# Output projection moved behind the states in seven pairs of eight, the wait on k's squares and the second half of the weights' split re-ordered

## What was changed

In the turns with t = 1 to 7, `project_out` moves from ahead of `norms` to behind `states`; at t = 0 it stays. The wait for k's squares leaves `norms` (but for the first two pairs) and stands in the body, ahead of the other waits. On ScalarE the hi part of the weights' second half moves from the end of the turn before to behind q's hi part. On GpSimd the lo part of that half moves behind `ln_rstd_of` and `scale_gate`, which run only at t = 0; in the other turns its place among GpSimd's operations is the same.

```diff
@@ gpsimd, body
                     split_weights(u, 0)
-                    split_weights(u, 1)
                     if t == 0 and not last:
                         ln_rstd_of(b + 1)
                     if t == 0 and not first:
                         scale_gate(b - 1)
+                    split_weights(u, 1)
                     if u + 2 < PAIRS:
                         invert_norms(u + 2)
@@ tensor
             def norms(n):
+                if n < 2:
+                    pe.wait_ge(k_sq_ready, n + 1)
                 pe.wait_ge(q_sq_ready, n + 1)
-                pe.wait_ge(k_sq_ready, n + 1)
                 if some(n):
                     pe.wait_ge(norm_sq_ready, n)
@@ tensor, body
-                    if first and t == 3:
-                        pe.wait_ge(wo_hi_ready, 1)
-                        pe.wait_ge(wo_lo_ready, 1)
-                    if not (first and t < 3):
+                    if t == 0 and not first:
                         project_out(u - 3)
 
+                    if more:
+                        pe.wait_ge(k_sq_ready, n + 1)
...
                     states(u, half, pair, NP * b + (4 if t < 4 else 8))
 
+                    if first and t == 3:
+                        pe.wait_ge(wo_hi_ready, 1)
+                        pe.wait_ge(wo_lo_ready, 1)
+                    if t and not (first and t < 3):
+                        project_out(u - 3)
                     if more:
                         spread_norms(n)
@@ scalar
             copy_weights(0, 0)
-            copy_weights(0, 1)
...
                         scale_q(n)
+                    copy_weights(u, 1)
...
                         copy_weights(u + 1, 0)
-                        copy_weights(u + 1, 1)
```

## What the kernel has to compute

```python
def attention(X):                       # X is layernorm(x); 16 heads of 64
    q, k, v = heads(X @ Wq.T), heads(X @ Wk.T), heads(X @ Wv.T)
    q = q / max_n(norm(q[n]));  k = k / max_n(norm(k[n]))      # one scale for a head
    num = cumsum(v) + einsum(q, cumsum(k v^T))
    den = arange(1, n + 1) + einsum(q, cumsum(k))
    return (num / den) @ Wo.T + bo

g = silu(ffn(x));  result = x + attention(layernorm(x)) * g
```

## The kernel as it stood

| what | value |
|---|---|
| time, median of 3 runs | 991.52 us (990.35 to 992.27) |
| profiled execution | 990.34 us, span 988.5 us |
| PE busy | 935.3 us, 95% of the span |
| VectorE (DVE), ScalarE (ACT), GpSimd (POOL) busy | 828.3, 698.0, 630.7 us |
| granted clock of TensorE | 0.994 |
| one subtraction for the weights' lo part on GpSimd (L457) | 1160 ns, 256 times |
| both halves of `attend_own` in the chain of waits (L693, 24 products) | 0.83 us |
| idle time of PE at `spread_norms` put down to VectorE's norms (L642) | 7.1 us, 17 times |

### Profiler output for the unedited kernel

How to read it: one execution, slowest core, us unless ns; L and a number is a source line. 1 busy time by engine, 2 the same in 40 slices (tenths; PEclk the granted TensorE clock), 3 DMA queues, 4 the chain that set the end, 5 groups by cost and what they waited for, 6 DMA issues and landing times.

```text
span 988.5 us, 38487 instructions
## 1 busy us (share of the span) xinstructions
PE 935.3 (95%) x15063; PEld 585.0 (59%) x15063; DVE 828.3 (84%) x1949; ACT 698.0 (71%) x1348; POOL 630.7 (64%) x668
## 2 busy tenths in 40 slices
PE   4699999999999999999999999999999999999995
PEld 1356566566666666565665665666665666656663
DVE  6788988888888888888888898888888888898773
ACT  5577777767767677777767777777776777776772
POOL 6466756657666666766666576665766665675664
PEclk9999999999999999999999999999999999999998
DMA  4133353543535344452534434344353544434433
GB/s 141 21 64 78 69 109 64 85 86 69 106 62 106 68 84 85 74 104 60 98 78 74 98 63 108 65 85 89 71 97 68 105 69 83 88 70 93 65 80 65
DMA packets 288820, 80.20 MB, mean 81 GB/s; under 512 B 262016, under 2 KB 288256, under 8 KB 288640
## 3 DMA queue, kind: packets, MB, share of 16 engines
q1 hardware_dynamic: 288640, 77.73, 41.5%
HBM read 11.08 MB, written 4.19 MB: 15 GB/s over the span
## 4 chain that ended last, share of the span: by engine, by line
PE 55%; issue 14%; DVE 14%; POOL 13%; ACT 2%; DMA 1%; POOLq 0%; DVEq 0%; ACTq 0%
PE b_o L693 7%; POOL w_lo L457 7%; PE b_s L667 6%; PE b_n L636 5%; DVE b_n L1185 4%; PE b_s L584 4%; PE b_s L586 4%; PE b_s L585 4%; PE b_n L642 3%; DVE xn L1140 2%; PE b_o L686 2%; PE b_y L584 2%; POOL hid_lo L468 2%; PE b_y L586 2%; PE b_y L585 2%
## 5 line engine op out<-in xcount | busy, mean ns | idle before, releaser
L457 POOL TENSOR_TENSOR w_lo<-weights,w_hi 128x512 f16<-128x512 f32 x256 | 291.5, 1160 | 15.5 <-ACT w_hi L953 15.5
L450 POOL TENSOR_TENSOR norm_inv<-norm_prod,minus_half 128x1 f32<-128x1 f32 x128 | 69.2, 541 | 304.4 <-DVE norm_prod L1197 300.1
L1168 DVE SCALAR_TENSOR_TENSOR weights<-b_s,causal 128x512 f32<-128x512 f32 x256 | 164.6, 684 | 0.5 <-PE b_s L667 0.4
L940 ACT ACTIVATE k_hi<-b_k,norm_inv 128x512 f16<-128x512 f32 x127 | 87.2, 687 | 109.7 <-POOL norm_inv L450 109.7
L953 ACT ACTIVATE w_hi<-weights 128x512 f16<-128x512 f32 x256 | 149.1, 620 | 3.7 <-DVE weights L1168 1.7
L463 POOL TENSOR_TENSOR o_lo<-o,o_hi 128x512 f16<-128x512 f32 x127 | 147.2, 1159 | 0.7 <-ACT o_hi L966 0.7
L1185 DVE TENSOR_REDUCE b_n<-b_n 128x1 f32<-128x256 f32 x128 | 55.0, 430 | 97.7 <-PE b_n L636 97.7
L959 ACT ACTIVATE state_hi<-b_o 128x198 f16<-128x198 f32 x128 | 42.9, 335 | 129.7 <-PE b_o L652 129.7
L693 PE MATMUL b_o<-v_hi,w_hi 128*128 128x66 f16 x1024 | 113.3, 194 | 0.0
L693 PE MATMUL b_o<-v_lo,w_hi 128*128 128x66 f16 x1024 | 112.3, 193 | 0.0
L693 PE MATMUL b_o<-v_hi,w_lo 128*128 128x66 f16 x1024 | 111.5, 193 | 0.0
(11 more groups left out here) (255 smaller groups left out, 2964.1 us busy)
## 6 DMA issues: line engine op xcount, KB each, us to landing
x_in<-X SPq DMA_DIRECT2D x16, 256.0 KB, 3.3
x_res<-X SPq DMA_DIRECT2D x16, 256.0 KB, 3.3
out<-out_sb SPq DMA_DIRECT2D x16, 256.0 KB, 2.6
k_tok<-k_hi SPq DMA_TRANSPOSE x128, 2.4
k_tok<-k_lo SPq DMA_TRANSPOSE x128, 2.6
oT_hi<-o_hi SPq DMA_TRANSPOSE x127, 3.2
oT_lo<-o_lo SPq DMA_TRANSPOSE x127, 2.4
wv<-WvT SPq DMA_DIRECT2D x1, 512.0 KB, 3.9
```

The lines of the kernel that those rows point to most:

```text
L457: pool.tensor_tensor(w_lo[:, h], weights[:, h], w_hi[:, h], ALU.subtract).then_inc(w_lo_ready[h], 1)
L940: act.activation(k_hi[:, n % 2], k_bank(n), ACT.Copy, scale=norm_inv[:, 0:1]).then_inc(k_hi_ready, 1)
L1168: dve.scalar_tensor_tensor(out=weights[:, h], in0=b_s_both[:, h].rearrange("p (c q) -> p c q", c=C), scalar=W_SCALE, in1=causal_all, op0=A ...
```

## A guess before measuring

The prediction took TensorE, busy 95% of the span, as the bound. It summed 991.5 - 25 (turns t = 2 to 7) + 14 (t = 0) to a written 982 us, and predicted 981 us, range 964 to 992.

## On the chip

Change in run time: -1.6%.

The changed kernel takes 975.11 us (median of 4 runs, 973.64 to 976.31) beside 991.67 us for the kernel before (990.35 to 992.27). The ratio is 0.9836, with a 95% interval of 0.982 to 0.9851: 16.6 us less. The profiled execution took 975.64 us, its span is 973.8 us.

What follows compares the result with a forecast made beforehand.

Steps and rivals of the forecast that it cites:

- the gain: On TensorE, turns t = 2 to 7: 0.27 us less for each of about 92 turns, 25 us less.
- The terms of the sum: Whole kernel: 991.5 us before, 25 us less in turns t = 2 to 7, 14 us more at t = 0.
- the price: At t = 0: 1.0 us more for each of 14 batches, 14 us more.
- The gap at the spread of the norms: TensorE between last states and spread, waiting for VectorE's reduction: the projection fills it, 0.3 us less a turn.
- The wait for k's squares: TensorE ahead of `norms`: they come at 476.07, k's squares end at 476.19, some 0.1 us lost a turn.
- The stall at t = 0: TensorE, second half of `attend_own`: GpSimd's lo part ends near 459.5, wanted near 458.6, a stall of 0.9 us.
- The scaled k: Behind GpSimd's moved lo part at t = 0: inverse norms and scaled k 1.1 us later, so t = 1 gains nothing.
- The rival to the other side: k's squares cut the gain to 0.13 us a turn (12 us), t = 0 stalls 1.4 us (20 us): about 999 us; slower 0.15.

## Review

### Why the prediction was right or wrong

**The measured outcome and its main cause.** The kernel went from 991.67 to 975.11 us, and it is TensorE's part that made it faster: with ScalarE and GpSimd left as they were, the projection behind the states and the new place of the wait on k's squares took 972.06 us. Behind the states the projection fills the time in which TensorE stood for VectorE's reduction of the norms, which is worth 0.30 us in a turn where nothing else comes in its way (t = 7). The full gain needs both edits. The projection moved alone gave 983.07 us, the wait moved alone 991.26 us beside 991.46 us for the kernel before, which is no difference. `norms` are TensorE's sums of the squares of q and k. Once the projection no longer stands ahead of them, k's squares are what they wait for last, and the order in which TensorE takes its waits decides how long after the squares they start: 0.05 us with the wait in its new place, 0.10 or 0.25 us in its old one. The new place of the weights' second half costs 3.0 us of that gain (975.11 against 972.06 us), and 4.6 us when done alone on the kernel before.

**Direction and time.** A faster kernel was forecast, 981 us in a range of 964 to 992 us. The time lies in the range, and the gain came out at 16.6 us for the 10.5 us forecast. The terms of the sum, 991.5 - 25 + 14, make 980.5 us and not the 982 us written behind them. Two of them were mis-sized, in opposite directions: the gain by about 8 us and the price by about 12 us. That 981 lies so near to 975 is in part luck.

**The gap at the spread of the norms: right.** The estimate was 0.3 us for each turn in which the projection covers VectorE's reduction of the norms, which the spread (TensorE's product that takes the reduced norms) waits for. In the turn t = 7, where k's squares are long there, the turn became 0.30 us shorter (8.36 to 8.06 us). The parts are seen too: from the first states to the spread it is 1.30 us with 0.65 us of projection in it, where it was 0.82 us without, and from the spread to the scores 0.22 instead of 0.32. The load for the spread (PEld is TensorE's weight load) began with the spread in the kernel before, and begins 0.21 us ahead of it, under the projection's last product, in the changed kernel. In the turn t = 3, before:

```profile
477.38 0.28 PE L652 MATMUL b_o<-v_hi,k_tok 128*64 128x198 f16 x2
...
478.20 0.30 PEld L642 LDWEIGHTS b_n<-norm_cols,head_rows 128*128 128x128 f32 x2 [0.22 <-DVE norm_cols L1187]
...
478.52 0.23 PE L667 MATMUL b_s<-q_hi,k_hi 64*128 64x128 f16 x2
```

and in the changed kernel, where the spread itself is the row at 472.68:

```profile
471.38 0.28 PE L653 MATMUL b_o<-v_hi,k_tok 128*64 128x198 f16 x2
...
472.47 0.38 PE L586 MATMUL b_y<-oT_hi,wo_lo 128*128 128x512 f16 x1
472.47 0.41 PEld L643 LDWEIGHTS b_n<-norm_cols,head_rows 128*128 128x128 f32 x2
472.68 0.28 PE L643 MATMUL b_n<-norm_cols,head_rows 128*128 128x4 f32 x2
...
472.90 0.23 PE L668 MATMUL b_s<-q_hi,k_hi 64*128 64x128 f16 x2
```

**The wait for k's squares: right in kind, mis-sized.** The prediction saw that `norms` would come 0.1 us too early for k's squares, and then kept 0.27 of the 0.3 us because the wait's new place might save a little. The turns t = 2, 4, 5 and 6 gained 0.16 us, t = 3 gained 0.20 us: with t = 7 a mean of 0.19 us for the turns t = 2 to 7, or about 17 us for 92 turns instead of 25. With k's squares not read at all, the turns t = 2 to 6 became shorter by a further 0.10 to 0.11 us each: that is the wait. The kernel then took 967.15 us, to which t = 0 gave 0.17 us a batch by a way of its own, told below. It is not that the new place saved nothing; it is what kept the price down to 0.1 us. With the wait back in its old place the turns t = 3 to 5 took 0.2 us more than in the changed kernel, and the time was 985.68 us. The prediction took this for a trifle, and it carries 10.6 us.

**The stall at t = 0: right in kind, far too large.** The prediction put the end of GpSimd's lo part of the weights' second half, a subtraction now behind the deviation and the gate, at 7.1 us into the turn and a stall of 0.9 us on TensorE, with nothing won at t = 1: 1.0 us a batch, 14 us. The lo part ended 6.30 us into the turn, TensorE stood 0.42 us for it, t = 0 became 0.32 us longer and t = 1 0.17 us shorter: about 2 us for 14 batches. The 0.32 us are three parts. With ScalarE and GpSimd as before, t = 0 is 0.27 us shorter, because GpSimd and VectorE come to it earlier; the stall for the lo part adds 0.42 us; and a stall that the prediction did not have adds 0.17 us, told below. The step that failed is that the deviation and the gate would start where they did before. They start 0.78 us earlier in the turn (3.16 us for 3.94 us), because VectorE hands over the variance earlier: 0.58 of the 0.78 us are one operation. In the kernel before, the first of VectorE's small operations for the moments took 0.73 us; the timelines of DVE and POOL of the kernel before show it end with GpSimd's pair of subtractions:

```profile
454.90 0.73 DVE L1116 TENSOR_TENSOR ln_gap<-ln_stats 128x4 f32<-128x4 f32 x1
```

```profile
453.33 2.27 POOL L457 TENSOR_TENSOR w_lo<-weights,w_hi 128x512 f16<-128x512 f32 x2 [0.18 <-ACT w_hi L953]
```

454.90 + 0.73 is 455.63, and 453.33 + 2.27 is 455.60. With the second subtraction moved away the same operation took 0.15 us in the changed kernel and 0.16 us in the run that had only the weights' part, so the edit that put the lo part behind the deviation also made the deviation come earlier. The Trainium skill states in "SBUF — State Buffer", section "SBUF: two separate sides", that a VectorE operation with two inputs in SBUF and a GpSimd operation that reads SBUF share a pair of ports, and that whichever starts first keeps it for its whole instruction; the traces agree, with 0.73 and 0.15 us for the same operation. The hold only moved, though: VectorE's product of the norms, which also reads SBUF alone, starts at 452.13 in the changed kernel, 0.02 us after the moved subtraction, takes 1.15 us and ends with it at 453.28. This is the stall of 0.17 us that the prediction did not have: VectorE's masked scores come behind that product, and v's first product of the next turn, which waits for them, starts 0.20 us after the last output instead of 0.03 us. With k's squares not read, the product of the norms began 0.08 us ahead of the subtraction and took 0.22 us, the stall was gone, and t = 0 took 6.80 us instead of 6.97.

The scaled k came far less late than counted. GpSimd's inverse norms, which stand behind the moved subtraction in its list, start 6.39 us into the turn instead of 6.05 us (453.36 - 446.97, and 458.43 - 452.38 by the lines of the kernel before), where 1.1 us of delay had been counted. Against the end of the longer turn that is no delay, 0.58 us ahead of it for 0.60 us, and so the turn t = 1 could gain its 0.17 us.

```profile
452.38 0.38 PE L584 MATMUL b_s<-wv_hi,x_hi 128*128 128x512 f16 x1
```

```profile
458.43 0.54 POOL L450 TENSOR_TENSOR norm_inv<-norm_prod,minus_half 128x1 f32<-128x1 f32 x1
```

**The rival to the other side** was a wait for k's squares that eats the gain down to 0.13 us a turn while the stall costs 1.4 us. Its first half nearly came true (0.16 us in most turns), its second did not.

### What to carry to other kernels

When independent work is moved from ahead of a product into a later gap, ask what that product now waits for last: the cover that the work gave is lost there. Where a product has several waits, put the one that will end last where the product itself carries it (here: first in the program); it was worth nothing with work in front and 11 us without. A small operation that is several times as long at one place as elsewhere can be held by another engine: look for an operation there that ends with it. An edit that moves the holder moves what stands behind the held operation, and can hold another one in its place.

### What the runs showed of the hardware

- The delay from the end of the last awaited operation to the start of the first product of `norms` depends on the order of its waits: 0.05 us when that wait is the product's own, 0.10 us when it is one of two ahead of it, 0.25 us when it heads a list of four. The Trainium skill's "Perfetto Trace Analysis", section "Identifying Dependency Chains", says that an instruction that waits on several engines may have extra instructions with the other waits put in front of it; the traces agree: their records show one wait on the product's weight load and one or two wait instructions ahead of it.
- Two of VectorE's operations whose operands all lie in SBUF were stretched to the end of a GpSimd subtraction that had started before them: 0.15 to 0.73 us, and 0.22 to 1.15 us. The second began 0.02 us behind the subtraction; where it began 0.08 us ahead of it, it kept its 0.22 us. An operation that reads PSUM kept its length: v's lo part at t = 0 took 0.69 us in the kernel before, with GpSimd at work all the while, and 0.68 us in the changed kernel, with GpSimd idle but for its first 0.05 us.
- The start of the program differs between the profiles, and no run here shows whether the change has a part in that: the eight profiles of this case have a granted clock of 0.51 to 0.93 of full speed from 26 to 37 us. In the changed kernel's profile the clock granted from 26 to 37 us was 0.65 of full speed, with v's products 0.43 us apart (the lower level, 1.2 GHz), and TensorE stood idle for 1.77 us ahead of 31.02; in the profile of before it was 0.93, with 0.22 us (2.4 GHz), and the same 1.77 us of idle time ahead of 30.23. The first turn began 1.9 us later in the changed kernel's profile, so the two spans differ by only 14.7 us, though sixteen batches gained some 1.0 us each.
